# Two attentions: the first group's feed-forward beside the second group's third phase, the following norm's statistics moved, and a first chain of two passes

## The diff under test

Four things. (a) The loop of phase 5 of group 0 and the loop of phase 3 of group 1 become one loop, in which each step issues the step of phase 3 first. For that the feed-forward of group 0 uses the banks 0, 1 and 2, and group 1 keeps its normalized values in the buffers `k1` and `q1`, which are free by then, in place of `hat` and `n`. (b) The normalizing of group 0 for its last sum goes, pass by pass, into the steps of phase 4 of group 1 on ScalarE, and the last sum and the next stage's statistics of group 0 into the steps of phase 5 of group 1 on VectorE. GpSimd's list is put in the same new order. (c) The first roots of the layer cover two passes in place of one, and ScalarE normalizes passes 2 and 3 inside the first steps of phase 1 in place of ahead of them. (d) Waits are rewritten to match.

```diff
+        SUMS = ((1, 0), (2, 0), (1, 1), (3, 0), (2, 1), (3, 1))
+        def made(norm, p):
+            at = SUMS.index((norm, p // Q))
+            return Q * at + p % Q // (2 if at == len(SUMS) - 1 else 1) + 1
+        def hat_of(p):
+            return (hat, k1)[p // Q][:, p % Q, :]
+        def n_of(p):
+            return (n, q1)[p // Q][:, p % Q, :]
+        def ff_bank(k, p):
+            return bank[(0, 5)[p // Q] + k]
...
             def turn_hat(p):
                 pe.wait_ge(hatted[2], p + 1)
                 pe.wait_ge(n2_t_made, p)
-                if p % Q == 0:
+                if p == 0:
+                    pe.wait_ge(exped, PASSES)
+                if p == Q:
                     pe.wait_ge(s2_t_made, p + Q)
                 for t in range(PASS_TILES):
-                    last = nc.tensor.transpose(tile(bank[5], t), tile(hat[:, p % Q, :], t), ident[:, :])
+                    last = nc.tensor.transpose(tile(ff_bank(0, p), t), tile(hat_of(p), t), ident[:, :])
...
# TensorE
             for i in STEPS:
+                phase_3(1, i)
                 phase_5(0, i)
-            for i in STEPS:
-                phase_3(1, i)
             for i in STEPS:
                 phase_4(1, i)
...
# GpSimd
-            for g in range(GROUPS):
-                for i in range(Q):
-                    scale_and_shift(1, Q * g + i, row(BETA))
-                for i in range(Q):
-                    scale_and_shift(2, Q * g + i, beta_b2[:, :].unsqueeze(1).broadcast_to(tiles))
-                for i in range(0, Q, 1 if g == 0 else 2):
-                    scale_and_shift(3, Q * g + i, row(BETA))
+            for norm, g in SUMS:
+                for i in range(0, Q, 2 if norm == 3 and g == 1 else 1):
+                    scale_and_shift(norm, Q * g + i, beta_b2[:, :].unsqueeze(1).broadcast_to(tiles) if norm == 2 else row(BETA))
...
# VectorE
             def phase_0(g):
                 for i in range(Q):
                     take_stats(0, Q * g + i, of_pass(x_all, Q * g + i))
-                    if g == 0 and i == 0:
-                        roots(0, g, 1e-5, slice(0, PASS_TILES))
-                roots(0, g, 1e-5, slice(0 if g else PASS_TILES, GROUP_TILES))
+                    if g == 0 and i == 1:
+                        roots(0, g, 1e-5, slice(0, 2 * PASS_TILES))
+                roots(0, g, 1e-5, slice(0 if g else 2 * PASS_TILES, GROUP_TILES))
...
             for i in STEPS:
+                phase_3(1, i)
                 phase_5(0, i)
+            roots(1, 1, EPS)
             roots(3, 0, EPS)
-            phase_6(0)
-            for i in STEPS:
-                phase_3(1, i)
-            roots(1, 1, EPS)
             for i in STEPS:
                 phase_4(1, i)
             roots(2, 1, EPS)
             for i in STEPS:
                 phase_5(1, i)
+                if i < Q:
+                    last_sum(i)
+                    next_stats(i, i + 1)
             roots(3, 1, EPS)
             phase_6(1)
...
# ScalarE
-            for i in range(Q):
-                norm(0, i, of_pass(x_all, i), of_pass(xn, i))
+            norm_x(0)
+            norm_x(1)
             for i in STEPS:
                 phase_1(0, i)
+                if i + 2 < Q:
+                    norm_x(i + 2)
...
             for i in STEPS:
+                phase_3(1, i)
                 phase_5(0, i)
-            for i in range(Q):
-                norm_hat(3, i)
-            for i in STEPS:
-                phase_3(1, i)
             for i in STEPS:
                 phase_4(1, i)
+                if i < Q:
+                    norm_hat(3, i)
```

More of the change, by code:

```diff
@@ L2346, in turn_att @@
                 if p % Q == 0:
-                    pe.wait_ge(n2_t_made, p)
+                    pe.wait_ge(s2_t_made, p)
                 for t in range(PASS_TILES):
@@ L2355, in project_q2 @@
                 if p % Q == 0:
-                    pe.wait_ge(h_biased, p)
+                    pe.wait_ge(y2_made, p)
                 nc.tensor.matmul(bank[6][:, :], w[:, WQ2, :], att_t[:, p % 2, :], start=True, stop=True).then_inc(q2_done, 1)
@@ L2362, in scores_2 @@
                 pe.wait_ge(s2_lowered, p)
-                if p % Q == 0:
-                    pe.wait_ge(y3_made, p)
                 for t in range(PASS_TILES):
@@ L2399, in up @@
                 pe.wait_ge(h_biased, p)
-                if p % Q == 0:
+                if p == Q:
                     pe.wait_ge(y2_made, p + Q)
-                nc.tensor.matmul(bank[6][:, :], w[:, W1, :], n2_t[:, p % 2, :], start=True, stop=True).then_inc(h_done, 1)
+                nc.tensor.matmul(ff_bank(1, p)[:, :], w[:, W1, :], n2_t[:, p % 2, :], start=True, stop=True).then_inc(h_done, 1)
             def down(p):
@@ L2406, in down @@
                 pe.wait_ge(y3_made, p)
-                if p % Q == 0:
+                if p == 0:
+                    pe.wait_ge(p_t_made, 2 * PASSES)
+                if p == Q:
                     pe.wait_ge(s2_lowered, p + Q)
                 for t in range(PASS_TILES):
-                    last = nc.tensor.matmul(tile(bank[7], t), h[:, p % 2, 1, 128 * t:128 * t + 128], w[:, W2, :], start=True, stop=True)
+                    last = nc.tensor.matmul(tile(ff_bank(2, p), t), h[:, p % 2, 1, 128 * t:128 * t + 128], w[:, W2, :], start=True, stop=True)
                 last.then_inc(ff_done, 1)
@@ L2488, in scale_and_shift @@
                 pool.wait_ge(hatted[norm], p + 1)
-                if norm == 1 and p >= Q:
-                    pool.wait_ge(summed, p - Q + 1)
                 if norm > 1:
                     pool.wait_ge((y2_made, y3_made)[norm - 2], p + 1)
-                source, to = by_tile(hat[:, p % Q, :]), by_tile(n[:, p % Q, :])
+                source, to = by_tile(hat_of(p)), by_tile(n_of(p))
                 nc.gpsimd.tensor_tensor(to, source, row(GAMMA), ALU.mult).then_inc(n_scaled, 1)
-                pool.wait_ge(n_scaled, 3 * Q * (p // Q) + Q * (norm - 1) + p % Q // (2 if norm == 3 and p >= Q else 1) + 1)
+                pool.wait_ge(n_scaled, made(norm, p))
                 nc.gpsimd.tensor_tensor(to, to, beta, ALU.add).then_inc(n_made, 1)
@@ L2560, in add_att_2 @@
                 dve.wait_ge(att2_done, p + 1)
-                dve.wait_ge(n_made, 3 * Q * (p // Q) + p % Q + 1)
+                dve.wait_ge(n_made, made(1, p))
                 for t in range(PASS_TILES):
-                    last = nc.vector.scalar_tensor_tensor(tile(of_pass(y, p), t), tile(bank[6], t), top2[:, p % Q, 2, t:t + 1], tile(n[:, p % Q, :], t), ALU.mult, ALU.add)
+                    last = nc.vector.scalar_tensor_tensor(tile(of_pass(y, p), t), tile(bank[6], t), top2[:, p % Q, 2, t:t + 1], tile(n_of(p), t), ALU.mult, ALU.add)
                     if t < PASS_TILES - 1:
@@ L2578, in add_ff @@
                 dve.wait_ge(ff_done, p + 1)
-                dve.wait_ge(n_made, 3 * Q * (p // Q) + Q + p % Q + 1)
-                nc.vector.tensor_tensor(of_pass(y, p), bank[7][:, :], n[:, p % Q, :], ALU.add).then_inc(y3_made, 1)
+                dve.wait_ge(n_made, made(2, p))
+                nc.vector.tensor_tensor(of_pass(y, p), ff_bank(2, p)[:, :], n_of(p), ALU.add).then_inc(y3_made, 1)
                 dve.wait_ge(y3_made, p + 1)
@@ L2585, in last_sum @@
                 x = of_pass(x_all, p)
[L2586 to L2590, removed]
+                if p < Q or p % 2 == 0:
+                    dve.wait_ge(n_made, made(3, p))
+                nc.vector.scalar_tensor_tensor(x, n_of(p), 0.0, x, ALU.max, ALU.add).then_inc(summed, 1)
             def next_stats(p, count):
@@ L2621, in scale_and_shift @@
                 tiles = [128, PASS_TILES, 128]
-                source, to = (ap.rearrange("p (t n) -> p t n", n=128) for ap in (hat[:, p % Q, :], n[:, p % Q, :]))
+                source, to = (ap.rearrange("p (t n) -> p t n", n=128) for ap in (hat_of(p), n_of(p)))
                 chain.wait()
@@ L2663, in phase_6 @@
             def phase_6(g):
-                if g == 0:
-                    for i in range(Q):
-                        last_sum(i)
-                    for i in range(Q):
[L2668 to L2675, removed]
+                for p in range(Q * g, Q * g + Q, 2):
+                    scale_and_shift(p + 1)
+                    last_sum(p + 1)
+                    next_stats(p + 1, p + 1)
+                    last_sum(p)
+                    next_stats(p, p + 2)
             phase_0(0)
@@ L2711, in norm @@
             def norm(k, p, source, to):
-                act.wait_ge(rooted[k], p // Q + 1 + (1 if k == 0 and p > 0 else 0))
+                act.wait_ge(rooted[k], p // Q + 1 + (1 if k == 0 and p > 1 else 0))
                 for t in range(PASS_TILES):
@@ L2719, in norm_hat @@
             def norm_hat(k, p):
[L2720 to L2723, removed]
+                if k > 1:
+                    act.wait_ge(n_made, made(k - 1, p))
                 if k == 3:
-                    act.wait_ge(n_made, 3 * Q * (p // Q) + Q + p % Q + 1)
```

(16 more changed lines are left out.)

## The program it belongs to

```python
def layer_norm(x, gamma, beta): ...   # over the last axis, EPS = 1e-3
def attention_head(x_k, x_v, x_q, Wk, Wq, Wv, use_mask): ...  # softmax(QK^T / sqrt(Lk)) V
# the layer, per batch entry
inputs = _layernorm(x)
a1 = attention_head(inputs, inputs, inputs, Wk1, Wq1, Wv1, use_mask=True)
n1 = layer_norm(inputs + a1, gamma, beta)
a2 = attention_head(ctx, ctx, a1, Wk2, Wq2, Wv2, use_mask=False)
n2 = layer_norm(n1 + a2, gamma, beta)
f  = leaky_relu(n2 @ W1 + b1, 0.2) @ W2 + b2
x  = x + relu(layer_norm(n2 + f, gamma, beta))
x  = x + ffn(_layernorm(x))          # the next stage: takes statistics of the new x
```

## The kernel as it stood

| | us |
|---|---|
| median of three runs | 4423.32 (4418.15 to 4425.26) |
| the profiled execution, time | 4414.45 |
| the profiled execution, span | 4412.6 |
| this layer in the trace, from its first statistics to its last | 3714.9 to 3970.2 |
| busy over the whole span: PE / DVE / ACT / POOL | 3968.6 / 3577.9 / 2960.0 / 2218.5 |

### Its profile

One profiled execution on the slowest core, in us unless ns is written; L12 is line 12 of the kernel. 1 busy time (PEld: TensorE's weight loads), 2 busy tenths in 40 slices (PEclk: granted clock), 3 DMA queues, 4 the chain that ended last, 5 costly groups with the idle time before them and its releaser, 6 DMA issues. The chain is left out here.

```text
span 4412.6 us, 117906 instructions
## 1 busy us (share of the span) xinstructions
PE 3968.6 (90%) x43247; PEld 2389.2 (54%) x43247; DVE 3577.9 (81%) x8501; ACT 2960.0 (67%) x5496; POOL 2218.5 (50%) x1398
## 2 busy tenths in 40 slices
PE   8989999999999999999999999999999854737735
PEld 5645555555555555555555555555555533525534
DVE  7878999899998999989999899989999756466341
ACT  3437778778777778778778778778778655636302
POOL 1016666666666666666666666666666400130006
PEclk9999999999999999999999999999999966868558
DMA  3002223323223323233223332232322200000102
GB/s 103 1 2 66 65 66 69 82 65 70 65 64 87 70 63 68 65 84 71 66 63 68 83 71 66 65 91 65 70 66 66 53 1 13 1 0 14 67 8 37
DMA packets 187147, 249.17 MB, mean 56 GB/s; under 512 B 88660, under 2 KB 129110, under 8 KB 186326
## 3 DMA queue, kind: packets, MB, share of 16 engines
q1 hardware_dynamic: 181078, 238.37, 23.0%
q0 software_dynamic: 5632, 4.33, 0.8%
HBM read 39.55 MB, written 14.30 MB: 12 GB/s over the span
## 5 line engine op out<-in xcount | busy, mean ns | idle before, releaser
L1446 POOL TENSOR_TENSOR f_rot_a<-f_rot_a,f_rot_b 128x1024 f32<-128x1024 f32 x384 | 908.3, 2371 | 302.5 <-DVE f_rot_b L1180 197.2
L1454 POOL TENSOR_TENSOR f_rot_a<-f_rot_a,f_norm 128x1024 f32<-128x1024 f32 x384 | 731.3, 1904 | 648.0 <-DVE f_norm L1198 524.6
L874 PE MATMUL f_bank<-f_w_vo,f_xs_t 128*32 128x512 f32 x6144 | 815.8, 603 | 0.2
L1177 DVE TENSOR_TENSOR f_rot_a<-f_bank,f_rot 128x512 f32<-128x512 f32 x768 | 523.3, 682 | 66.8 <-ACT f_squares L1541 32.5
L1550 ACT ACTIVATE f_vo<-f_bank 128x512 f32<-128x512 f32 x768 | 458.7, 597 | 170.9 <-PE f_bank L874 163.2
L1541 ACT ACTIVATE f_squares<-f_bank 128x512 f32<-128x512 f32 x768 | 455.9, 594 | 116.3 <-PE f_bank L860 68.8
L1564 ACT ACTIVATE f_k_t<-f_bank 64x512 f32<-64x512 f32 x768 | 452.7, 589 | 104.0 <-PE f_bank L896 99.5
L1180 DVE TENSOR_TENSOR f_rot_b<-f_bank,f_rot 128x512 f32<-128x512 f32 x768 | 505.9, 674 | 0.0
L1460 POOL TENSOR_TENSOR f_prob<-f_score,f_stat 128x512 f32<-128x512 f32 x384 | 400.5, 1043 | 188.4 <-DVE f_stat L1230 187.8
L1184 DVE TENSOR_REDUCE f_sums<-f_squares 128x16 f32<-128x1024 f32 x384 | 464.6, 1210 | 4.6 <-ACT f_squares L1541 4.6
L906 PEld LDWEIGHTS f_bank<-f_k_t,f_q_t 128*32 128x32 f32 x12288 | 345.3, 110 | 179.5 <-issue 100.2
(11 more groups left out here) (459 smaller groups left out, 7380.8 us busy)
## 6 DMA issues: line engine op xcount, KB each, us to landing
f_vo_off<-f_vo SPq DMA_DIRECT2D x1152, 128.0 KB, 2.3
f_vo_off<-f_vo SPq DMA_DIRECT2D x384, 64.0 KB, 2.1
f_vo_dram<-f_vo_pair SPq DMA_DIRECT2D x48, 128.0 KB, 1.8
f_x_shifted<-s_all SPq DMA_DIRECT2D x48, 128.0 KB
f_x_shifted<-s_all SPq DMA_DIRECT2D x48, 127.0 KB
f_w_qk<-in_Wqk SPq DMA_DIRECT2D x10, 512.0 KB, 4.3
f_w_vo<-f_vo_dram SPq DMA_DIRECT2D x10, 512.0 KB, 4.8
e_w<-in_e_W SPq DMA_DIRECT2D x2, 2048.0 KB, 9.9
```

The lines of the kernel that those rows point to most:

```text
L874: done = nc.tensor.matmul(bank[V][32 * w:32 * w + 32, :], x[:, at:at + 32], w_vo[:, 4 * g:4 * g + 4, w // 2, :], start=True, stop=True)
L1177: nc.vector.tensor_tensor(rot_a[:, slot, n, :].rearrange("p (h d) -> p h d", h=GROUP), source, c_tab, ALU.mult)
L1446: nc.gpsimd.tensor_tensor(rot_a[:, slot, :, :], rot_a[:, slot, :, :], rot_b[:, g, :, :], ALU.add).then_inc(rot_summed, 1)
L1454: nc.gpsimd.tensor_tensor(heads, heads, over(norm[:, 16 * g:16 * g + 16], [128, 16, HEAD_DIM]), ALU.mult).then_inc(qk_normed, 1)
```

## Forecast, written ahead of the run

The prediction took the layer to be bound by the order of the engines' lists and by hand-overs, with no engine full. Its terms, -21 + 1 + 3 - 4 = -21 us, gave 4402 us, range 4390 to 4414.

## On the chip

About level: a run takes 0.34% less time than it did.

| | before | changed |
|---|---|---|
| median, us (8 runs each) | 4423.41 (4418.15 to 4426.93) | 4407.72 (4401.08 to 4416.05) |
| ratio | | 0.9966, 95% interval 0.9955 to 0.9977 |
| span of the profiled execution | 4412.6 | 4405.2 |
| this layer, first statistic to the next stage's first roots | 258.9 | 245.4 |

The kernel is 15.7 us faster; the interval of the ratio leaves room for 10 to 20 us. The profiled execution of before ran 9 us under its own median, so the difference of the two spans says less than the medians. Outside this layer the kernel took 4153.7 us in that trace, and 4156.4 to 4163.1 us in the six others of this document, in which the same instructions run there; that is scatter. The layer itself, which is 13.5 us shorter in the pair of traces, can be compared directly.

What follows compares the result with a forecast made beforehand.

Steps and rivals of the forecast that it cites:

- The layer is bound by the order of the lists and by hand-overs, not by a full engine: Where the change acts: no engine is full; 63.4 us pass with PE busy 31.3, VectorE 33.5, ScalarE 24.4 us.
- Phase 4 of the second group starts 21 us earlier: Phase 4 of group 1, which started at 3905.97, starts some 21 us earlier as sums and statistics leave the path.
- a merged loop of about 40 us with about 10 us a full step: Merged loop: four full steps of about 10 us each, about 40 us in all.
- The full clock that it asked for: Merged loop: the estimate of about 10 us a step holds if PE gets the full clock.
- The serial chain the forecast named: Each merged step hands over in order: feed-forward sum, add of the attention, softening, exponent, normalizing, transposes, products.
- Phase 4 grows by 1 us for four more normalizings on ScalarE: Phase 4 of group 1: four more normalizings of 1.65 us make ScalarE as long as VectorE, about 1 us given back.
- Phase 5 of the second group keeps 3 us of the 8 us added to VectorE: Phase 5 of group 1: 8 us more beside 12.3 of 26.7 busy; its end is VectorE's alone, about 3 us stay.
- The layer's start gains 4 us: Layer's start: ScalarE's 4.7 us of normalizing goes behind the first copy; first projection about 4 us earlier.
- The way to the other side: Merged step a serial chain at half clock, 14 us or more; moved work costs 14 us: about 4432 us; slower 0.04.

## Looking back

### Why the time came out at 4407.7 us, and what the prediction had right and wrong

The main cause of the gain is that the first group's last sums and the next stage's statistics left the path between its feed-forward and the second group's fourth phase. That path, from ScalarE's first normalizing of the feed-forward to its first normalizing of the fourth phase, took 65.6 us before and 43.5 us after. With the loops merged but this work put back, the path took 65.3 us and the kernel 4420.2 us, 3.6 us under before, and the interval of the ratio reached 1.0001. With the work moved but the loops apart, the path took 40.5 us and the kernel 4407.2 us, the changed kernel's time. So the moved work carries the change, 12.5 us of kernel time, and the merge that gave it its name gained nothing as it stands. The new first chain is in both of these kernels, and is the part of the change to which the 3.6 us left with the moved work put back fit.

The forecast was 4402 us with a range of 4390 to 4414. The sum held in direction and range; one of its terms did not.

- **The layer is bound by the order of the lists and by hand-overs, not by a full engine.** Right. Moving a single call, the exponent of the second attention, to the end of ScalarE's merged step took the kernel from 4407.7 to 4398.9 us, and the stretch between the two roots around the merged loop from 47.7 to 36.8 us, with VectorE busy for 23 us and ScalarE for 20 us of it either way. TensorE's granted clock went from 0.81 to 0.90 with it; its busy time fell by 3.9 us, so by an estimate at least 7 of the 10.9 us are the order of the list.
- **Phase 4 of the second group starts 21 us earlier, after a merged loop of about 40 us with about 10 us a full step.** Right in size: the path is 22.1 us shorter, and the merged loop took 41.0 us from its first normalizing to its last statistics. The steps were less even than the forecast had them: 5.8, 8.3 and 11.1 us from one normalizing to the next. The full clock that it asked for was not there, 0.81 was granted. The serial chain the forecast named (sums on VectorE, softening, exponent, normalizing, transposes) is the one that held it, since the step fell to 5.9 us once the exponent was out of it. What the forecast did not ask is whether the loops one after the other would do as well. They did 3.0 us better: one loop in which each step waits for both chains was no shorter than two loops. With the exponent at the end of the step it was: 36.8 us from root to root, against 44.6 us with the loops apart, and 4398.9 us against 4407.2 us for the kernel.
- **Phase 4 grows by 1 us for four more normalizings on ScalarE.** This step failed: it grew by 7.9 us, from 20.6 to 28.5. The forecast counted ScalarE's work and left out that GpSimd's scale and shift of the first group moved along, behind that of the second group, to where VectorE takes the roots that open phase 5. The small operations of the roots, with two inputs in SBUF, waited for GpSimd's operations of 1.26 us: 1.12 to 1.19 us each in place of 0.17, and 7.46 us for the roots in place of 2.30. The roots' first operation, with one input in SBUF, was held too: 0.47 us in place of 0.17, ending at 3903.37 as GpSimd's ended at 3903.34. Without that GpSimd work (the first group's gamma and beta left out) the roots took 2.30 us, phase 4 23.4 us and the kernel 4402.8 us. The remaining 2.7 us are the part for which the forecast had 1 us. In them ScalarE waits 2.4 us ahead of its first added normalizing for the added roots, two of whose operations also waited for GpSimd (1.26 and 1.13 us). What that wait is worth in the 2.7 us was not tested.
- The Trainium skill, in "SBUF — State Buffer", section "Who interferes with whom", says that a VectorE instruction with two SBUF inputs contends with a GpSimd instruction that reads SBUF, and that the later one is blocked outright, not slowed. The trace agrees: the blocked operation started at 3904.77 and ended at 3905.95, GpSimd's ended at 3905.92.
- **Phase 5 of the second group keeps 3 us of the 8 us added to VectorE.** Right: it grew by 3.5 us, from 26.6 to 30.1. VectorE's third and fourth sums stand between the steps at the end of the loop, where it has no idle time to hide them, as forecast. About 0.9 us of the 3.5 is another thing, which the forecast did not have: VectorE waits 0.91 us for the last product, which took 2.05 us in place of 1.13, with a granted clock of 0.67 in the phase in place of 0.76.
- **The layer's start gains 4 us.** Low at its place, and near in the end in part by luck. The forecast had the first projection 4 us earlier, and it came 5.9 us earlier. It had ScalarE's 4.7 us of normalizing go behind the first copy; of that the second pass's 1.6 us stayed ahead of it, but ScalarE's wait of 4.35 us for the second roots, which it did not count, went away, less 1.2 us by which the first roots, now of two passes, come later. The first scores come 6.5 us earlier, always 24.9 us after the first statistic. Up to the feed-forward 2.8 us of that were left in the compared pair of traces, and about 4.5 us in the mean of five traces with the new chain against two with the old one. Why 2 us of the 6.5 are lost on the way is open; the stretch between also varies by 2 us and more from trace to trace (94.1 us at a granted clock of 0.89, 96.0 us at 0.86 for the same work).
- **The way to the other side: the merge gains nothing, and the moved work costs its whole 14 us, about 4432 us.** Two of its parts came near. The merge gained nothing, and phases 4 and 5 grew by 11.4 us together, where the forecast's sum had 4. It failed in putting nothing for the sums that leave the path, which are 21.8 us with the loops merged (65.3 against 43.5 us); and the longest step took 11.1 us, not 14.

In the pair of traces the layer's terms add up: -2.8 up to the feed-forward, -22.1 on the path, +7.9 in phase 4, +3.5 in phase 5, together -13.5 us, from 258.9 to 245.4. The medians differ by 15.7 us, with room for 10 to 20, so the layer's 13.5 us are within what was measured for the kernel. Had phase 4 grown by 1 us as forecast, that account would read -20.4, close to the -21 of the forecast.

What stays open besides: the 3.0 us by which the loops apart have the shorter path are one trace each, and the two kernel times (4407.2 and 4407.7 us) do not resolve them.

### What to carry to other kernels

When a change both overlaps two loops and takes work off the path between them, price the two separately, for the second may be all of it. In a merged loop follow one step through every in-order list: a call that waits for the other loop's chain (here a 0.42 us exponent) sets the pace of both, and its place in the list can be worth more than the overlap. When work moves to a later phase, move all its engines in the sum, GpSimd too: look for VectorE operations with two SBUF inputs at the place where GpSimd's part lands, above all for short chains that gate a whole phase.

### What the runs showed of the hardware

- Operations on 16 columns, 0.17 us alone, took 1.12 to 1.19 us while GpSimd ran operations of 1.26 us back to back; of the ten such two-input operations in the roots that close phase 4, five ran into one. What is paid is the rest of GpSimd's operation: an operation from 3904.77 ended at 3905.95, as GpSimd's ended at 3905.92. One operation with a single SBUF input was held as well, for 0.47 us in place of 0.17. The profile counts this time as busy, which is why VectorE's busy time in phase 4 rose from 13.7 to 22.9 us with 2.3 us of work added.
- TensorE's granted clock differed between two executions of the same work (0.89 and 0.86), and so did the length of the stretch (94.1 and 96.0 us) and TensorE's busy time in it (70.6 and 73.8 us).
